# Inverse square root on VectorE, ELU without an offset, and one more stage of lag in the node stages of a two-layer graph network

## What was changed

The variance's inverse root leaves ScalarE: VectorE starts it from an integer shift and subtraction on the number's bits and makes three Newton steps, twelve small instructions for a group with the one that forms `nmr`. They are generators (`root_steps`, `attention_steps`, `out_steps`) whose next instruction is issued between the wide instructions of the following group. TensorE and VectorE run one iteration more per stage, so that `bend` takes group i - 2 and the products or transposes back follow it. ELU becomes max(n - 1, -1) + exp(-relu(-n)): three passes on ScalarE in place of two, and nothing is left to take out later. Left out below: the allocation and filling of tiles, and the columns of `vcol` that hold the negated and shifted weights and biases.

```diff
-                    blocks, n_ = slice(4 * g, min(4 * g + 4, NB)), k * NG + g
-                    act.wait_ge(S("var"), 3 + n_ + 1)
-                    act.activation(rstd[:, blocks], var[:, blocks], ACT.Ln).then_inc(S("std"), 1)
-                    act.wait_ge(S("std"), 3 + 2 * n_ + 1)
-                    act.activation(rstd[:, blocks], rstd[:, blocks], ACT.Exp, scale=-0.5).then_inc(S("std"), 1)
                     act.wait_ge(S("nmr"), k * NG + g + 1)
...
-                        act.activation(expo[g % 2][:, 0:n], bank(g)[:, 0:n], ACT.Exp, bias=bias, scale=w)
-                        act.activation(fl(nodes[1])[:, 4 * g * P:4 * g * P + n], bank(g)[:, 0:n], ACT.Relu, bias=bias, scale=w).then_inc(S("bent"), 1)
+                        e = expo[g % 2][:, 0:n]
+                        act.activation(e, bank(g)[:, 0:n], ACT.Relu, bias=vcol[:, 10 + k:11 + k], scale=vcol[:, 7 + k:8 + k]).then_inc(S("below"), 1)
+                        act.activation(fl(nodes[1])[:, 4 * g * P:4 * g * P + n], bank(g)[:, 0:n], ACT.Identity, bias=vcol[:, 12 + k:13 + k], scale=w)
+                        act.wait_ge(S("below"), (k - 1) * NG + g + 1)
+                        act.activation(e, e, ACT.Exp, scale=-1.0).then_inc(S("bent"), 1)
...
-                if l == 1:
-                    pe.matmul(bank(g)[:, 0:nb * P], minus[:, :], W4[:, 0:nb * P], start=True, stop=False, skip_group_check=True)
                 for j in range(nb):
                     b = 4 * g + j
-                    pe.matmul(bank(g)[:, j * P:(j + 1) * P], nodes[0][:, b, :], Wx[:, 0:P], start=(l == 0), stop=True, skip_group_check=True)
+                    pe.matmul(bank(g)[:, j * P:(j + 1) * P], nodes[0][:, b, :], Wx[:, 0:P], start=True, stop=True)
...
             def finish(k):
-                for g in range(NG + 1):
-                    if g < NG:
-                        if k == 0:
-                            if g == 0:
-                                y_group(0)
-                            if g + 1 < NG:
-                                y_group(g + 1)
+                if k == 0:
+                    y_group(0)
+                for i in range(NG + 2):
+                    if k == 0 and i + 1 < NG:
+                        y_group(i + 1)
+                    if k > 0 and i < NG:
+                        residual(k - 1, i)
+                    if i >= 2:
+                        if i == 2 and k < 2:
+                            pe.wait_ge(S("Wx"), k + 1)
+                        if k < 2:
+                            next_hw(k, i - 2)
                         else:
-                            residual(k - 1, g)
-                    if g > 0:
-                        if k < 2:
-                            if g == 1:
-                                pe.wait_ge(S("Wx"), k + 1)
-                            next_hw(k, g - 1)
-                        else:
-                            back(g - 1)
-                    if g < NG:
-                        normed_T(k, g)
+                            back(i - 2)
+                    if 1 <= i <= NG:
+                        normed_T(k, i - 1)
...
+            def did(instruction):
+
+                c.did(instruction)
+                return c.n
+
+            def root_steps(k, g):
+
+                blocks = slice(4 * g, min(4 * g + 4, NB))
+                x, r, t = var[:, blocks], rstd[:, blocks], rsq[:, blocks]
+                m = did(v.tensor_scalar(t.bitcast(I32), x.bitcast(I32), 1, None, ALU.arith_shift_right))
+                yield
+                c.wait(m)
+                m = did(v.tensor_scalar(r.bitcast(I32), t.bitcast(I32), -1.0, 1597463007.0, ALU.mult, ALU.add))
+                yield
+                for _ in range(3):
+                    c.wait(m)
+                    m = did(v.tensor_tensor(t, r, r, ALU.mult))
+                    yield
+                    c.wait(m)
+                    m = did(v.scalar_tensor_tensor(t, t, -0.5, x, ALU.mult, ALU.mult))
+                    yield
+                    c.wait(m)
+                    m = did(v.scalar_tensor_tensor(r, t, 1.5, r, ALU.add, ALU.mult))
+                    yield
+                c.wait(m)
+                v.scalar_tensor_tensor(nmr[:, blocks], mv[:, blocks, 0], -1.0, r, ALU.mult, ALU.mult).then_inc(S("nmr"), 1)
+                yield
+
+            def nothing():
+                return iter(())
+
+            def run(steps, n=99):
+                for _ in range(n):
+                    next(steps, None)
+
             def finish(k):
 
                 l = k - 1
-                after = {}
-                for i in range(NG + 2):
-                    g, blocks = i, slice(4 * i, min(4 * i + 4, NB))
+                made = {}
+                for i in range(NG + 3):
+                    blocks = slice(4 * i, min(4 * i + 4, NB))
                     n = blocks.stop - blocks.start
-                    if g < NG:
+                    root = root_steps(k, i - 1) if 1 <= i <= NG else nothing()
+                    last = nothing()
+                    if i >= 3:
+                        last = attention_steps(k, i - 3) if k < 2 else out_steps(i - 3)
+                    if i == NG:
+                        run(root)
+                    if i < NG:
                         m = nodes[1][:, blocks, :]
-                        got = bank(g)[:, 0:n * P].rearrange("p (b f) -> p b f", f=P)
+                        got = bank(i)[:, 0:n * P].rearrange("p (b f) -> p b f", f=P)
+                        if 1 <= i:
+                            c.wait(made[i - 1])
                         if k == 0:
-                            v.wait_ge(S("y"), g + 1)
-                            c.did(v.tensor_tensor(m, got, bc(b2, 1, [P, n, P]), ALU.add))
+                            v.wait_ge(S("y"), i + 1)
+                            run(root, 1)
+                            m4 = did(v.tensor_tensor(m, got, bc(b2, 1, [P, n, P]), ALU.add))
+                            run(root, 2)
+                            run(last, 3)
                         else:
                             r = m.rearrange("p b (h c) -> p b h c", c=C)
                             share, loop = al[:, blocks, 0:H], al[:, blocks, H:H2]
-                            if g == 0:
+                            if i == 0:
                                 v.wait_ge(S("back_in"), 32 * k)
-                            v.wait_ge(S(f"al_in{AL_PART[g]}"), k * 16 * sum(AL_PART[b // 4] == AL_PART[g] for b in range(NB)))
-                            c.did(v.scalar_tensor_tensor(inv[:, blocks, :], share, 1e-16, loop, ALU.add, ALU.add))
-                            c.did(v.tensor_tensor(r, r, bc(loop, 3, [P, n, H, C]), ALU.mult))
-                            c.wait()
-                            c.did(v.reciprocal(inv[:, blocks, :], inv[:, blocks, :]))
-                            if g == 0:
+                            v.wait_ge(S(f"al_in{AL_PART[i]}"), k * 16 * sum(AL_PART[b // 4] == AL_PART[i] for b in range(NB)))
+                            m1 = did(v.scalar_tensor_tensor(inv[:, blocks, :], share, 1e-16, loop, ALU.add, ALU.add))
+                            run(root, 1)
+                            m2 = did(v.tensor_tensor(r, r, bc(loop, 3, [P, n, H, C]), ALU.mult))
+                            run(root, 1)
+                            c.wait(m1)
+                            m1 = did(v.reciprocal(inv[:, blocks, :], inv[:, blocks, :]))
+                            if i == 0:
                                 v.wait_ge(S("sum"), NSUP + 1 + k * PAIRS)
+                            c.wait(m2)
                             v.tensor_tensor(m, m, got, ALU.add).then_inc(S("summed"), 1)
-                    if k < 2 and i >= 2:
-                        attention(k, i - 2)
-                    if k == 2 and i >= 2:
-                        out_group(i - 2)
-                    if g < NG and k > 0:
-                        v.wait_ge(S("summed"), l * NG + g + 1)
-                        c.wait()
-                        c.did(v.tensor_tensor(r, r, bc(inv[:, blocks, :], 3, [P, n, H, C]), ALU.mult))
-                    if 1 <= i <= NG:
-                        bend(k, i - 1)
-                    if g < NG:
-                        if k > 0:
-                            v.wait_ge(S("resid"), l * NG + g + 1)
-                            c.wait()
-                            step(v.tensor_tensor(m, m, got, ALU.add))
-                            c.did(v.tensor_scalar(m, m, -10.0, 10.0, ALU.max, ALU.min))
-                        c.wait()
-                        for b in group(g):
-                            c.did(v.bn_stats(stats[:, b, :], nodes[1][:, b, :]))
-                        c.wait()
-                        for b in group(g):
-                            c.did(v.bn_aggr(mv[:, b, :], stats[:, b, :]))
-                        c.wait()
-                        v.tensor_scalar(var[:, blocks], mv[:, blocks, 1], EPS, None, ALU.add).then_inc(S("var"), 1)
-                        v.wait_ge(S("std"), 3 + 2 * (k * NG + g + 1))
```

(96 more changed lines are left out.)

## The computation

```python
h = relu(x @ ip_w1 + ip_b1)
h = layer_norm(h, ip_ln_w, ip_ln_b)
h = h @ ip_w2 + ip_b2
h = clip(relu(layer_norm(h, pn_w, pn_b)), -10.0, 10.0)            # node stage 0
...                                                              # tw: features of an edge, from its weight
g = gat_conv(h, src, dst, tw, g1_w, ..., g1_b) + h
g = elu(layer_norm(clip(g, -10.0, 10.0), n1_w, n1_b))             # node stage 1
g2 = gat_conv(g, src, dst, tw, g2_w, ..., g2_b) + g
return elu(layer_norm(clip(g2, -10.0, 10.0), n2_w, n2_b))         # node stage 2; x is added to it
```

```python
def layer_norm(x, w, b, eps=1e-05):
    mu = x.mean(-1, keepdims=True)
    var = ((x - mu) ** 2).mean(-1, keepdims=True)
    return (x - mu) * jax.lax.rsqrt(var + eps) * w + b
```

## The kernel as it stood

| | before |
|---|---|
| median of 3 runs | 2295.98 us (2293.86 to 2303.44) |
| profiled execution, its own time | 2294.82 us |
| span of the profile | 2293.1 us |
| TensorE matmuls (PE) busy | 1558.4 us, 68% |
| VectorE (DVE) busy | 1480.8 us, 65% |
| GpSimd (POOL) busy | 1388.4 us, 61% |
| ScalarE (ACT) busy | 715.1 us, 31% |
| mean granted TensorE clock, full speed being 1 | 0.811 |
| chain of work that ended last | POOL 31%, PE 22%, issue 14%, DVE 12%, DMA 11%, ACT 7% |

### Profiler output for the unedited kernel

How to read it: one execution, slowest core, us unless ns; L and a number is a source line. 1 busy time by engine, 2 the same in 40 slices (tenths; PEclk the granted TensorE clock), 3 DMA queues, 4 the chain that set the end, 5 groups by cost and what they waited for, 6 DMA issues and landing times.

```text
span 2293.1 us, 34971 instructions
## 1 busy us (share of the span) xinstructions
PE 1558.4 (68%) x10204; PEld 1150.2 (50%) x10205; DVE 1480.8 (65%) x3897; ACT 715.1 (31%) x1058; POOL 1388.4 (61%) x1449
## 2 busy tenths in 40 slices
PE   2895999889999279565661487855656605878653
PEld 1452444444444179364551377755556504777542
DVE  6661545545555886736997877754679977777455
ACT  1111333333333256266770100000667701000015
POOL 1006777777774430026777777777577777777770
PEclk8996999999999589676665699987655557999875
DMA  3664555545553567105554411111155534111111
GB/s 106 239 278 124 155 158 162 160 139 160 159 152 111 161 216 246 38 20 156 140 143 104 134 52 53 53 54 35 25 168 141 141 82 161 53 53 53 52 32 29
DMA packets 151340, 269.27 MB, mean 117 GB/s; under 512 B 29951, under 2 KB 97672, under 8 KB 142401
## 3 DMA queue, kind: packets, MB, share of 16 engines
q1 hardware_dynamic: 95328, 148.51, 20.5%
q0 software_dynamic: 51744, 112.80, 17.8%
q10 hardware_dynamic: 4178, 6.79, 1.2%
HBM read 191.17 MB, written 76.81 MB: 117 GB/s over the span
## 4 chain that ended last, share of the span: by engine, by line
POOL 31%; PE 22%; issue 14%; DVE 12%; DMA 11%; ACT 7%; SPq 2%; DVEq 0%; POOLq 0%; ACTq 0%
POOL ring L543 20%; POOL ring L487 11%; PE ps L922 6%; PE ps L937 5%; DMA src<-lo_d 4%; DVE ring L1641 2%; PE ps L810 2%; DMA v_spill<-ring 2%; DMA ring<-kv_table,idx 2%; PE ps L871 1%; SPq L287 1%; ACT oh L717 1%; PE ps L862 1%; ACT oh L719 1%; DVE node L1135 1%
## 5 line engine op out<-in xcount | busy, mean ns | idle before, releaser
L543 POOL DMA_INDIRECT ring<-row_table,idx x832 | 811.7, 976 | 253.6 <-issue 251.1
L922 PE MATMUL ps<-ring,wk 128*128 128x128 f32 x3328 | 450.9, 292 | 174.6 <-DVE wk L1652 163.9
L922 PEld LDWEIGHTS ps<-ring,wk 128*128 128x128 f32 x3328 | 413.1, 200 | 212.3 <-issue 211.4
L487 POOL DMA_INDIRECT ring<-kv_table,idx x416 | 406.4, 977 | 128.8 <-issue 125.6
L1652 DVE TENSOR_SCALAR wk<-iota,relbT 128x256 f32<-128x256 f32 x832 | 275.5, 378 | 155.5 <-PE ps L922 153.9
L1042 PE MATMUL ps<-A,oh 128*128 128x100 bf16 x2496 | 202.8, 266 | 126.7 <-ACT oh L719 120.2
L1042 PEld LDWEIGHTS ps<-A,oh 128*128 128x128 bf16 x2496 | 182.9, 132 | 146.5 <-issue 115.1
L1426 DVE COPY ring<-ps 8x512 f32<-8x512 f32 x103 | 69.9, 679 | 202.6 <-PE ps L841 202.6
L522 POOL DMA_INDIRECT starts_d<-nst,starti x50 | 51.5, 1030 | 189.6 <-DVE nst L1277 178.1
L1574 DVE TENSOR_REDUCE weights<-wk 128x800 f32 (+1 forms) x104 | 163.6, 1573 | 0.1
L747 ACT ACTIVATE ps<-weights 128x512 f32<-128x512 f32 (+1 forms) x8 | 4.1, 515 | 505.5 <-DVE ring L1641 505.5
(11 more groups left out here) (277 smaller groups left out, 2295.6 us busy)
## 6 DMA issues: line engine op xcount, KB each, us to landing
v_spill<-ring SPq DMA_DIRECT2D x26, 1024.0 KB
ring<-v_spill SPq DMA_DIRECT2D x26, 1024.0 KB, 5.0
src<-lo_d SPq DMA_DIRECT2D x104, 256.0 KB
kv_table<-ring SPq DMA_DIRECT2D x24, 1024.0 KB, 4.0
ring<-row_table,idx POOLq DMA_INDIRECT x832, 2.5
ring<-kv_table,idx POOLq DMA_INDIRECT x440, 2.9
starts_d<-node SPq DMA_DIRECT2D x2, 1664.0 KB
node<-starts_d ACTq DMA_DIRECT2D x2, 1664.0 KB
```

Of the source, the lines that this page charges most:

```text
L487: pool.indirect_dma_start(kv_buf[h][:, j, :], None, kv_table, bass.IndirectOffsetOnAxis(ap=idx[:, h * SUP + j:h * SUP + j + 1], axis=0)).t ...
L543: pool.indirect_dma_start(rows[:, s, j, :], None, row_table[l], bass.IndirectOffsetOnAxis(ap=idx[:, s * SUP + j:s * SUP + j + 1], axis=0)) ...
L922: mm = pe.matmul(acc[:, ds(block * P + half * P, P)], onehot[:, half * P:(half + 1) * P], row, start=False, stop=True, skip_group_check=True)
```

## Expected

VectorE's order, with its waits for ScalarE, was taken to bound the node stages. Waits gone -65 us, root steps +19, extra iterations +3: -43 us, nearly all reaching the end, so 2252 us, range 2237 to 2271.

## Measured

The kernel now needs 1.7% less time.

The kernel took 2260.57 us (median of 4 runs, 2258.23 to 2262.59) against 2299.38 us before (2293.86 to 2303.44, 4 runs, three of them those of the table of before): a ratio of 0.983, 95% interval 0.980 to 0.986, so faster by 1.7%. Measured once more beside other kernels, on another chip, the ratio was 0.985 (0.983 to 0.988). The spans of the two profiles are 2293.1 and 2256.8 us, 36.3 us apart.

The account below looks back on a forecast made before the run.

Parts of the forecast that it names:

- What bounded the stages: Three node stages: no engine full, VectorE's order sets the pace, standing still twice per group for ScalarE; stage 2 groups 10.19 us apart.
- The step that missed: Node stages: VectorE's waits for root (36.2 us), ELU (21.6) and half the ReLU's 14.1 go, -65 us; no TensorE term.
- The root's cost: VectorE, 21 groups: twelve small root instructions at 0.14 us, 1.7 us a group against 0.8 before, +19 us.
- The drain: Each stage's end: one more iteration costs about 1 us, +3 us in all.
- How much reaches the end: Nearly all the gain: stage 1's products precede edge work, gathers wait for stored products, stage 2 ends the kernel.
- The other way: Small steps stall VectorE 0.3 us each, extra iteration costs 3 us a stage; about 2294 us, chance 0.03 (within 0.5%).
- Table loads: Node stages: ScalarE reloads its tables twice a group during VectorE's waits, 1.28 us each; no separate term.

## Afterwards

### Why the prediction was right in direction and range, and 7 us too hopeful

**What bounded the stages: right.** The prediction said that VectorE's own order sets the pace and that it stands still twice a group for ScalarE. Of 212.4 us in the three stages VectorE was idle for 97.4; after the change for 49.3 of 176.4. It forecast 43 us less; the medians are 38.8 us apart and the stages of the two profiles 36.0, the sum by which its terms are judged here.

**The main cause.** The time fell because the results of ScalarE (inverse root and nonlinearity) are used one iteration later and because the root's small steps run between VectorE's wide instructions. With the lag alone, root still on ScalarE with both table loads a group, the stages (all three together, in the profiles) fell from 212.4 to 190.7 us and the time by 1.1%; with the root on VectorE in series and no lag, to 204.9 us and by 0.4%; with lag and root in series, to 189.5; with lag and interleaved root, as in the change, to 176.4 us and by 1.7%. So 21.6 of 36.0 us come with the lag: 16.2 us less standing still of VectorE and 5.4 us less busy time, as that kernel too has its other small steps between wide instructions. Of the rest most, 13.1 us, is had only when the root's steps are interleaved: in series and interleaved VectorE stands still alike (48.8 and 49.3 us), but is busy 140.7 us against 127.1. The ELU without an offset is no cause: with the old ELU put back the kernel took 2264.9 us, a ratio of 0.982, its interval overlapping that of the full change.

**The step that missed: waits for TensorE, put at nothing.** The prediction took 65 us of VectorE's waits for ScalarE away. Of 71.9 us on the four-block groups 11.7 are left, so 60.2 went. But VectorE now waits more for TensorE: on the four-block groups 10.1 us for the residual, 1.9 before, and 9.3 us for the products behind the attention terms, 1.7 before. In all, idle time fell by 48.1 us, where the waits and the drain together had been put at 62 less. The two groups before (busy time, mean ns | idle before, releaser), then one group of its stage 2 (start and duration in us):

```profile
L1236 DVE TENSOR_TENSOR node<-node,ps 128x512 f32<-128x512 f32 x12 | 8.2, 682 | 1.9 <-PE ps L982 1.9
...
L1273 DVE TENSOR_TENSOR ncol<-ps,less 128x32 f32<-128x32 f32 x6 | 1.1, 180 | 1.7 <-PE ps L1001 1.7
```

```profile
2250.47 1.92 PE L982 MATMUL ps<-ident,node 128*128 128x128 f32 x8
...
2252.19 0.69 DVE L1261 SCALAR_TENSOR_TENSOR node<-weights,node 128x512 f32<-128x512 f32 x1 [1.66 <-ACT node L695]
```

The residual's eight matmuls ended at 2252.39, under `bend` (L1261) and its wait of 1.66 us for ScalarE, which stood ahead of the residual. The change puts `bend` behind the residual. The wait for ScalarE is gone, and with it what had covered the matmuls: in a group of stage 2 after, they began at 2218.73 and took 2.08 us, and VectorE stood still for the last 0.56 us of that. This is read from the two traces; no run changes that order alone.

**The root's cost: about as counted, but other small steps became cheaper.** It was put at 19 us more work, twelve steps at 0.14 us against four before. VectorE's busy time in the stages grew by 12.1 us, 6.9 less. Against the kernel with the lag and the root on ScalarE it grew by 17.5 us (109.6 to 127.1), which is near the 19. The other 5.4 us that kernel had already saved with as many instructions as before. Beside a wide instruction a step cost 0.07 us, only between dependent ones 0.19.

The Trainium skill (Vector Engine (DVE) Microarchitecture Reference, section 5.2 Measured stream behaviour on trn2) puts the fixed cost of an instruction after queue overlap at about 75 ns; the 0.07 us of this trace agree.

**The drain: put too low.** The prediction gave one more iteration at a stage's end 1 us, 3 us in all. From the variance of a stage's last group to the stage's end it took 9.3, 10.3 and 8.6 us before and 12.6, 15.4 and 11.8 after: 11.7 us more. The three drains together, before and after (length in us, then busy time of each engine, DVE being VectorE, and the means of a drain):

```profile
sum 28.17, PE 11.84 PEld 9.70 DVE 10.87 ACT 16.29 POOL 9.54; mean PE 3.95 PEld 3.23 DVE 3.62 ACT 5.43 POOL 3.18
sum 39.87, PE 19.65 PEld 16.57 DVE 17.99 ACT 19.94 POOL 16.97; mean PE 6.55 PEld 5.52 DVE 6.00 ACT 6.65 POOL 5.66
```

Of the 11.7 us, 7.1 are VectorE's own work (10.9 to 18.0 us): the lag moves one more group's `bend` and attention steps behind that variance, and the last group's twelve root steps stand there in series. The other 4.6 us are standing still (17.3 to 21.9 us), against the 3 counted. Ahead of that variance standing still fell by 52.7 us (80.1 to 27.4), against the 65 counted. So most of the 14 us by which the idle time fell less than forecast lies ahead of the drain; 7 us less work than counted made up for half of it. The end of stage 1 after (start and duration in us; L1301 is `bend`, L1310 VectorE's taking of the products):

```profile
1630.86 0.15 DVE L1289 TENSOR_SCALAR var<-mv 128x1 f32<-128x1 f32 x1
...
1636.70 0.69 DVE L1301 SCALAR_TENSOR_TENSOR node<-node,weights 128x512 f32<-128x512 f32 x1 [2.05 <-ACT weights L691]
...
1641.06 0.19 DVE L1310 COPY ncol<-ps 128x32 f32<-128x32 f32 x1 [3.67 <-PE ps L995]
...
1642.41 0.29 DVE L1301 SCALAR_TENSOR_TENSOR node<-node,weights 128x128 f32<-128x128 f32 x1 [0.45 <-ACT weights L691]
```

Behind the last variance (1630.86) two groups still have to pass one after the other through scaling, transposes, three ScalarE passes, `bend` and products. Group 5's `bend` (the groups are numbered 0 to 6) comes at 1636.70 after 2.05 us of waiting, its products are in hand at 1641.06 after 3.67 us more, the last group's `bend` follows at 1642.41. In the steady part another group's wide work lies over these waits; here there is none left. The kernel before has 28.2 us of drain and the one with only the root moved 26.6; all five kernels measured with the lag have 39.5 us or more, wherever the root is made. Issuing the root steps at the head of an iteration did not shorten it (40.5 us), nor did putting TensorE's transposes ahead of its products in the last iterations (43.1 us); what would, is open.

**How much reaches the end: right.** Stages 0 and 1 stand ahead of edge work that takes as long as before (1092.7 and 1095.0 us), and the gathers move with it: the first gather of the second layer issues at 1649.52 in place of 1673.02, the last at 2185.8 in place of 2208.1. The spans differ by 36.3 us, the stages by 36.0.

**The other way: not met.** The prediction feared small steps that stall VectorE for 0.3 us each. In the stages after the change the instruction behind a root step, where it is not another root step, starts 0.06 to 0.12 us later in nearly every place, once 0.16, and elsewhere it waits for another engine. The drains grew by 3.9 us a stage, more than the 3 feared there, 1.5 of it standing still.

**Table loads.** They were named beside the waits. A load takes 1283 ns here and a group had two, for the logarithm and for the exponential. The Trainium skill (ScalarE: Activation LUTs, section What ACT_TABLE_LOAD costs) gives the same 1283 ns. The loads were not the cause: with the root on VectorE in series they are gone from the stages and the time fell by 0.4%, with the lag alone all 42 stay and it fell by 1.1%. Only the second load of a group lay in VectorE's wait: in one group of stage 2 before, the first began at 2252.18, the variance was written at 2255.30, and the second began at 2255.73.

### What to carry to other kernels

When an engine waits in its own order for a short round trip to another, first take the result one iteration later; then place small dependent steps between wide independent instructions, where here a step cost 0.07 us in place of 0.19. Moving the round trip's work onto the waiting engine without lag turns the wait into busy time and gains little. Before counting a wait as gone, look at what ran under it: here the residual's matmuls lay under a wait for ScalarE, and VectorE's wait for them grew from 1.9 to 10.1 us. Price a deeper pipeline by its drain too, walked through engine by engine: here, with seven groups a stage, the drains grew by 11.7 us, of which 4.6 were new standing still.

### What the runs showed of the hardware

The residual's eight matmuls took 1.13 us in the first group of stage 2 and 2.07 in the second. The stretches of the kernel after that hold them (stretch, its length, busy time of PE, PEld, DVE, ACT and POOL, granted TensorE clock as a share of full speed, DMA share, GB/s):

```profile
2198.30:2199.60 1.30, 1.13 (x8) 0.97 (x8) 0.73 (x2) 0.00 (x0) 0.96 (x2) 1.00 0.09 3
2203.90:2206.20 2.30, 2.07 (x8) 1.78 (x8) 1.21 (x7) 0.00 (x0) 1.69 (x3) 0.50 0.04 2
```

The granted clock is 1.00 in the first, right behind the long run of sums, and 0.50 in the second, 2.4 and 1.2 GHz, after TensorE had stood idle for 4.5 us. It is at the lower level in most of stage 2, before and after (means 0.61 and 0.58), and throughout the six drains (0.50); no run held the clock up there, so its part in the drains is open. VectorE's wait for the residual in stage 2 is, behind the first group, a wait for matmuls at that level.

With the old ELU's product put back, TensorE's mean granted clock over stage 1 was 0.70 against 0.58, and the stage was not longer (65.9 against 67.2 us) in spite of the additional product. That the higher clock pays for it is a reading, not shown by a run of its own.
